# MoE down product by token: gated rows stationary, w2 moving, its sum in two alternating PSUM banks, and the last norm and store in halves

## The chip, the cores and the metric

The kernel runs on one NeuronCore of a Trainium2 chip. Its engines are TensorE (PE in the profile, with PEld for its weight loads), VectorE (DVE), ScalarE (ACT), GpSimd (POOL) and SyncE (SP, which issues all DMAs here). They run side by side and meet at semaphores. The metric is the device time of one execution in microseconds; lower is better.

## What is computed

Two transformer layers with attention and an MLP run over 4 sequences of 1024 rows with 128 features. A LayerNorm of the sum of input and result follows, then a mixture of experts (MoE) with 16 experts of inner width 64, of which each token uses 4, and a shared expert. Another LayerNorm ends it. The change lies in the MoE and the last norm:

```python
scores = jax.nn.sigmoid(xt.astype(jnp.float32) @ gate_w.T)
...
def expert_body(y, args):
    w13_e, w2_e, c_e = args
    h = _silu_and_mul(xt @ w13_e.T)
    return (y + c_e[:, None] * (h @ w2_e.T), None)
y, _ = lax.scan(expert_body, jnp.zeros_like(xt), (w13, w2, comb.T))
y = y + _silu_and_mul(xt @ w13_s.T) @ w2_s.T
...
x = _layernorm(x + _L0_ffn_ref(...), axis=-1)
```

All is float32. Every expert is computed for every token, and `comb` holds zeros where an expert was not chosen.

## The kernel before

The program is written by hand: each engine has one list of instructions, and what one engine needs of another is a wait on a semaphore (`wait_ge`, or `after`, which leaves out a wait for zero). Nothing reorders the lists, so an instruction that waits holds up all that stands behind it on its engine.

Eight attention blocks (2 layers x 4 sequences) fill the first 580 us. The MoE follows. It has 8 tiles `g` of 512 tokens (`MT`), which lie as four groups `t` of 128 tokens (`HT` = 4). Each tile has 9 stages `p` (`STAGES`): 8 pairs of experts, two experts of 64 rows on the 128 partitions, and the shared expert. `e` = 9g + p numbers all stages, 0 to 71.

In a stage PE makes the gate and the up product of a pair (`project`, L489): three float32r matmuls each, with high and low parts of weights and tokens, 512 tokens wide, into a bank of `sc`. ACT takes the Silu of the gate (L705), DVE multiplies it with the up product (L919, `up_mul`) and with the token weights of the two experts (L927, `weigh`), which gives `hx`, one of three buffers of 128 inner rows x 512 tokens. PE then makes the down product (L513, `down`). It loads the pair's w2 (inner x features) as the stationary operand and streams `hx` through it, so that the sum of all stages stands in the bank `ob` with features on partitions and tokens along the row. The profile counts a float32 matmul as two records.

PE's list in a stage is `gate_up(p + 1)`, then a piece of the next tile's preparation, then `down(p - 1)`. The preparation of tile g + 1 (`prepare`) has three parts in the bank `mab`: the transposes of the normed tokens (L435, stage 1), the router's product (L442, stage 2) and the transposes of the token weights `comb` (L449, stage 5). Between the last two DVE chooses the experts (`route`, `route_end`): L873 `biased`, L876, L880, L883, L886, L889, L891, L893, L898 and L902 `comb`, spread over stages 2 to 4 with `up_mul` and `weigh` of these stages between them.

When a tile's sum is whole, ACT copies it from `ob` to SBUF (`sum_out`, L710, in stage 1 of the next tile), PE transposes it in four pieces into `mab` (`finish` of PE, L524, stage 3), and DVE adds the tokens (`finish` of DVE, L934, stage 3), takes the statistics (L938, stage 4) and their aggregates (L943, stage 5). POOL makes the inverse deviation (L1155, L1157, the power L1160, L1163), ACT the normed rows (`norm4`, L634), and SP stores them (L277). For tile 7 there is no next tile: all this stands one behind the other at the end, and DVE does the last scaling (`normalise_last`, L952) in place of ACT. The last block's own output projection and MLP (`TAIL_AT`: L402, L407, L414, L420) run within the first two tiles of the MoE.

Of the kernel before, what the change touches and what calls it, by code (L numbers as in the profile page):

```python
# [11 lines left out]
ALU = mybir.AluOpType  # L12
# [5 lines left out]
P = 128  # L18
# [5 lines left out]
HT = TILES // 2  # L24
# [3 lines left out]
PAIRS = EXPERTS // 2  # L28
# [55 lines left out]
def program(nc, x_in, a_w, wo_w, c_w, tables, ident_in, iota_in, moe_w13, moe_w2, moe_w2s, gate_wt, gate_b, out):  # L84
    ctx = ExitStack()
    with ctx:
# [62 lines left out]
        spare = [pt[i][:].rearrange("p b h k c -> p (b h k c)") for i in range(2)]  # L149
        sg, gu = ([spare[0][:, (2 * k + i) * MT:(2 * k + i + 1) * MT] for i in range(2)] for k in range(2))  # L150
        hx = [spare[0][:, k * MT:(k + 1) * MT] for k in (4, 5, 6)]
        yt = spare[1][:, 0:MT]
        z2, *res = (spare[1][:, k * MT:(k + 1) * MT].rearrange("p (t f) -> p t f", t=HT) for k in range(1, 4))
        zt = w13[0][:, 0:MT].rearrange("p (t f) -> p t f", t=HT)

        whi, wlo = ([*(qst[0][i][:, k, j * 2 * P:(j + 1) * 2 * P] for i in range(2) for j in range(PAIRS // 2)),
# [5 lines left out]
        tb, ob, mab, mcb = ps("tb"), ps("ob"), ps("mab"), ps("mcb")  # L162
        gbank = [sc[0][:, 0:HALF], sc[1][:, 0:HALF]]
        ubank = [sc[0][:, HALF:SEQ], sc[1][:, HALF:SEQ]]
        ybank, mbank = ob, mab


        x_loaded = [sem(f"x_loaded{b}") for b in range(BATCH)]
# [17 lines left out]
        w13_loaded = sem("w13_loaded")  # L186
        xin_loaded = [sem(f"xin_loaded{i}") for i in range(2)]
        z_done, st3_done, var3_done, rstd3_done, xt_done = sem("z_done"), sem("st3_done"), sem("var3_done"), sem("rstd3_done"), sem("xt_done")
        m_filled, m_read, f_filled, f_read = sem("m_filled"), sem("m_read"), sem("f_filled"), sem("f_read")
        gate_step, route_step, comb_done = sem("gate_step"), sem("route_step"), sem("comb_done")  # L190
        score_done, wrow_stored = sem("score_done"), sem("wrow_stored")
        wb_loaded = [sem(f"wb_loaded{i}") for i in range(WB_GROUPS)]
# [2 lines left out]
        g_filled, u_filled = sem("g_filled"), sem("u_filled")  # L195
        sg_done, gu_done, hx_done = sem("sg_done"), sem("gu_done"), sem("hx_done")
        down_done = sem("down_done")
        yt_done = sem("yt_done")
        st4_done, var4_done, rstd4_done, res_done = sem("st4_done"), sem("var4_done"), sem("rstd4_done"), sem("res_done")
        out_stored = [sem(f"out_stored{i}") for i in range(2)]  # L200

# [34 lines left out]
        def _(sp):  # L236
# [75 lines left out]
            for g in range(MTILES):  # L312
# [3 lines left out]
                    load_xin(g + 4)  # L316
                if g > 0:
                    store(g - 1)
            store(MTILES - 1)
            for i in range(2):  # L320
                sp.wait_ge(out_stored[i], 16 * MTILES // 2)


        @block.tensor
        def _(pe):
# [98 lines left out]
            def prepare(g, par, i):  # L424

                if i == 0:
                    pe.wait_ge(xt_done, g + 1)
                    if g == 0:
                        pe.wait_ge(proj_drained, A_FILLS * BLOCKS)
                    if g < 2:  # L430
                        pe.wait_ge(wo_drained, 2 * (BLOCKS - 1 + g))
                    after(pe, m_read, 3 * g)
                    after(pe, f_read, g - 2)
                    for t in range(HT):
                        last = nc.tensor.transpose(mbank[:, t * P:(t + 1) * P], xt[g % 3][:, t, :], ident[:])  # L435
                elif i == 1:
                    if g == 0:
                        pe.wait_ge(moe_loaded, 16 * 6)
                    pe.wait_ge(m_read, 3 * g + 1)
                    pe.wait_ge(xlo_done, g + 1)  # L440
                    for t in range(HT):
                        last = nc.tensor.matmul(mbank[:, t * EXPERTS:(t + 1) * EXPERTS], xtt[par][:, t * P:(t + 1) * P], gwt[:],  # L442
                                                start=True, stop=True)
                else:
                    pe.wait_ge(comb_done, g + 1)
                    pe.wait_ge(m_read, 3 * g + 2)
                    after(pe, f_read, g - 1)
                    for t in range(HT):
                        last = nc.tensor.transpose(mbank[0:EXPERTS, t * P:(t + 1) * P], comb[:, t, :], ident[:])  # L449
                last.then_inc(m_filled, 1)  # L450
# [52 lines left out]
            def down(e):  # L503

                g, p, s = e // STAGES, e % STAGES, e % 3
                if p == 0:
                    pe.wait_ge(pv_drained, o_fill(BLOCKS - 1, TILES - 1) + 1)
                    after(pe, yt_done, g)
                if p < PAIRS:
                    pe.wait_ge(hx_done, PAIRS * g + p + 1)  # L510
                else:
                    pe.wait_ge(gu_done, e + 1)
                nc.tensor.matmul(ybank[:], w2e[:, p, :] if p < PAIRS else w2s[:], hx[s], start=p == 0,  # L513
                                 stop=p == PAIRS).then_inc(down_done, 1)

            def finish(g):

                pe.wait_ge(yt_done, g + 1)
                if g + 2 < MTILES:
                    pe.wait_ge(m_read, 3 * (g + 2) + 2)  # L520
                else:
                    pe.wait_ge(m_read, 3 * MTILES)
                for t in range(HT):
                    last = nc.tensor.transpose(mbank[:, t * P:(t + 1) * P], yt[:, t * P:(t + 1) * P], ident[:])  # L524
                last.then_inc(f_filled, 1)

            def moe_tile(g, par, has_next, has_prev):

                for p in range(STAGES):
                    if p + 1 < STAGES:  # L530
                        gate_up(g, par, p + 1)
                    elif has_next:
                        gate_up(g + 1, 1 - par, 0)
                    if has_next and p == (1 if has_prev else 2):
                        prepare(g + 1, 1 - par, 0)
                    if has_next and p == (2 if has_prev else 3):
                        prepare(g + 1, 1 - par, 1)
                    if has_prev and p == 3:
                        finish(g - 1)
                    if has_next and p == (5 if has_prev else 6):  # L540
                        prepare(g + 1, 1 - par, 2)
                    if STAGES * g + p in TAIL_AT:
                        stage_c(BLOCKS - 1, *C_ORDER[TAIL_AT[STAGES * g + p]][:3])
                    if STAGES * g + p >= 1:
                        down(STAGES * g + p - 1)
# [4 lines left out]
            for g in range(MTILES):  # L550
                moe_tile(g, g % 2, g + 1 < MTILES, g > 0)
            down(STAGES * MTILES - 1)
            finish(MTILES - 1)


        @block.scalar
        def _(act):
# [146 lines left out]
                after(act, gu_done, e - 1)  # L704
                nc.scalar.activation(sg[s], gbank[s], ACT.Silu).then_inc(sg_done, 1)  # L705

            def sum_out(g):
                act.wait_ge(down_done, STAGES * (g + 1))
                after(act, f_filled, g)
                nc.scalar.copy(yt[:], ybank[:]).then_inc(yt_done, 1)  # L710

            for g in range(MTILES):
                par = g % 2
                for p in range(STAGES):
                    gate_silu(g, par, p)
                    if g == 0 and p == 0:
                        copy_attention(BLOCKS - 1, TILES - 1)
                    if p == 1 and g > 0:
                        sum_out(g - 1)
                    prepared = (1, 2, 5) if g > 0 else (2, 3, 6)  # L720
                    if g + 1 < MTILES and p in prepared:
                        prepare(g + 1, 1 - par, prepared.index(p))
                    if g + 2 < MTILES and p in (4, 5):
                        norm3(g + 2, range(2 * (p - 4), 2 * (p - 4) + 2))
                    if g > 0 and p in (7, 8):
                        norm4(g - 1, range(2 * (p - 7), 2 * (p - 7) + 2))
                    if STAGES * g + p in TAIL_AT:
                        mlp_item(BLOCKS - 1, *C_ORDER[TAIL_AT[STAGES * g + p]][:3])
            sum_out(MTILES - 1)


        @block.vector
        def _(dve):
# [195 lines left out]
            def finish(g, par, part):  # L929

                if part == 0:
                    dve.wait_ge(f_filled, g + 1)
                    after(dve, res_done, g)
                    nc.vector.tensor_tensor(z2[:], mbank[:].rearrange("p (t f) -> p t f", t=HT), xt[g % 3][:], ALU.add).then_inc(f_read, 1)  # L934
                elif part == 1:
                    dve.wait_ge(f_read, g + 1)
                    for t in range(HT):
# [5 lines left out]
                        last = nc.vector.bn_aggr(mv4[:, t, :], st4[:, t, :])  # L943
                    last.then_inc(var4_done, 1)

            def normalise_last():

                g = MTILES - 1
                dve.wait_ge(out_stored[g % 2], 16 * (g // 2))
                dve.wait_ge(rstd4_done, g + 1)  # L950
                for t in range(HT):
                    last = nc.vector.tensor_scalar(res[g % 2][:, t, :], z2[:, t, :], mv4[:, t, 0:1], rs4[:, t:t + 1],  # L952
                                                   ALU.subtract, ALU.mult)
                last.then_inc(res_done, 1)
# [171 lines left out]
            for g in range(MTILES):  # L1126
                par = g % 2
                for p in range(STAGES):
# [11 lines left out]
                    if g + 3 < MTILES and p >= STAGES - 2:  # L1140
                        gather(g + 3, 1 - par, p - STAGES + 2)
                    tail(STAGES * g + p)
            for part in range(3):
                finish(MTILES - 1, (MTILES - 1) % 2, part)
            normalise_last()


        @block.gpsimd
        def _(pool):
# [15 lines left out]
            def rstd(ready, value, rs, ve, mv, tiles, done):  # L1165

                pool.wait_ge(ready, value)
                nc.gpsimd.tensor_scalar(ve[:, tiles], mv[:, tiles, 1], EPS, None, ALU.add).then_inc(ve_done, 1)
                count[0] += 1
                pool.wait_ge(ve_done, count[0])  # L1170
                nc.gpsimd.tensor_tensor(rs[:, tiles], ve[:, tiles], epsneg[:], ALU.pow).then_inc(done, 1)

            def rstd1(n, half):
                rstd(var1_done, 2 * n + half + 1, rs1, ve1, mv1, slice(half * HT, (half + 1) * HT), rstd1_done)
# [31 lines left out]
            for g in range(MTILES):  # L1206
                for p in range(STAGES):
# [3 lines left out]
                        rstd4(g - 1)  # L1211
                    if g == 0 and p in (2, 7):
                        rstd2(BLOCKS - 1, p // 7)
            rstd4(MTILES - 1)

# [53 lines left out]
```

## Time and profile before

| | us |
|---|---|
| median of 3 runs | 781.73 |
| lowest and highest | 780.0, 783.12 |
| profiled execution, its own time | 782.19 |
| its span, first to last instruction | 780.4 |
| PE busy in the span | 737.0 |
| DVE busy | 524.9 |
| ACT busy | 503.2 |

The profiled execution's time is 1.8 us above its span and 0.5 us above the median. The attention blocks take the first three quarters of the span; the first L513 record starts at 581.3 us, the last piece of the sum is done at 771.4 us, and the remaining 9 us are the last tile's norm and store. Busy time of PE is modelled at its ends and overlaps from one matmul to the next, so the chain of waits, which counts each stretch of time once, tells more of PE than its busy share. In that chain a row is a start, a duration and a line; "issue" is a time in which the engine waited for nothing that the profile shows.

### The profile page before, as it was taken

What the parts mean: (1) busy time and instruction counts of PE and PEld (TensorE: products, weight loads), DVE (VectorE), ACT (ScalarE), POOL (GpSimd) and SP (SyncE); (2) the same over time, 40 slices, a digit from 0 to 9 for tenths busy, and PEclk for the clock granted to TensorE, in tenths of its full rate; (3) what the DMA queues carried; (4) which work ended last, traced back from release to release, by engine and by line L of the source; (5) the groups of instructions that cost most, each with busy time, mean ns of one, the idle gap of its engine ahead of it and who ended that gap; (6) DMA issues with size and microseconds to landing.
All of it is one profiled execution on the core that took longest, in us unless ns stands there. A gap on an engine that the chain in (4) does not pass through costs nothing.

```text
span 780.4 us, 14979 instructions
## 1 busy us (share of the span) xinstructions
PE 737.0 (94%) x5600; PEld 583.3 (75%) x5600; DVE 524.9 (67%) x1295; ACT 503.2 (64%) x966; POOL 71.9 (9%) x134
## 2 busy tenths in 40 slices
PE   5499999999999999999999999989999999999995
PEld 3377778887887788788778878868776776666663
DVE  4357576676658676664966666587559869877775
ACT  2377676869778785977787597669735554444432
POOL 1010110100001010000001000011001111010001
PEclk9699999999999999999999999999999999999998
DMA  4904202400510240052024004400052353444550
GB/s 124 278 8 113 51 1 55 109 1 2 141 37 2 55 108 5 2 123 68 2 55 108 1 3 105 138 16 14 1 110 53 72 137 82 103 97 116 123 123 28
DMA packets 29208, 54.09 MB, mean 69 GB/s; under 512 B 4176, under 2 KB 4816, under 8 KB 29008
## 3 DMA queue, kind: packets, MB, share of 16 engines
q1 hardware_dynamic: 29136, 53.13, 27.9%
q8 instruction: 45, 0.74, 0.4%
q14 instruction: 27, 0.22, 0.1%
HBM read 25.59 MB, written 2.36 MB: 36 GB/s over the span
## 4 chain that ended last, share of the span: by engine, by line
PE 82%; ACT 6%; DVE 5%; issue 3%; DMA 1%; POOL 1%; SPq 0%; DVEq 0%; POOLq 0%; ACTq 0%
PE sc L337 13%; PE sc L489 11%; PE mcb L420 8%; PE ob L349 7%; PE tb L360 7%; PE ob L513 7%; PE tb L349 7%; PE ob L360 6%; PE mcb L414 5%; PE mab L381 3%; ACT prob L571 3%; PE mcb L402 2%; PE mab L385 1%; PE mcb L407 1%; ACT pt L563 1%
## 5 line engine op out<-in xcount | busy, mean ns | idle before, releaser
L737 DVE TENSOR_REDUCE nmax<-sc 128x1 f32<-128x1024 f32 x128 | 156.0, 1219 | 127.9 <-PE sc L337 127.5
L337 PE MATMUL sc<-kst,qst 128*128 128x512 f32 x512 | 153.0, 422 | 9.4 <-DMA qst<-parts 9.4
L571 ACT ACTIVATE prob<-sc,nmax 128x1024 f32<-128x1024 f32 x128 | 144.5, 1129 | 18.7 <-DVE nmax L737 18.7
L563 ACT COPY pt<-ob 128x512 f32<-128x512 f32 x128 | 76.1, 594 | 63.4 <-PE ob L349 62.7
L489 PE MATMUL sc<-kst,qst 128*128 128x512 f32 x256 | 104.6, 490 | 0.0
L337 PEld LDWEIGHTS sc<-kst,qst 128*128 128x128 f32 x512 | 88.6, 193 | 21.3 <-DMA qst<-parts 9.6
L349 PE MATMUL ob<-ident,prob 128*128 128x128 f32 x512 | 79.9, 279 | 8.5 <-ACT att L577 4.7
L563 ACT COPY pt<-tb 128x512 f32<-128x512 f32 x128 | 75.8, 592 | 15.9 <-PE tb L349 15.9
L349 PE MATMUL tb<-ident,prob 128*128 128x128 f32 x512 | 81.1, 281 | 4.5 <-ACT pt L563 2.4
L489 PEld LDWEIGHTS sc<-kst,qst 128*128 128x128 f32 x256 | 48.0, 188 | 35.2 <-issue 29.5
L349 PEld LDWEIGHTS ob<-ident,prob 128*128 128x128 f32 x512 | 57.4, 142 | 21.6 <-ACT prob L571 8.0
L349 PEld LDWEIGHTS tb<-ident,prob 128*128 128x128 f32 x512 | 57.8, 142 | 18.2 <-ACT prob L571 7.7
L513 PE MATMUL ob<-pt,w2e 128*128 128x512 f32 x128 | 65.9, 597 | 0.0
L360 PEld LDWEIGHTS tb<-pt,v 128*64 128x64 f32 x1024 | 55.2, 137 | 13.9 <-issue 13.8
L414 PE MATMUL mcb<-xl2r,w1r 128*128 128x512 f32 x192 | 62.7, 435 | 1.4 <-ACT hb L615 1.4
L360 PEld LDWEIGHTS ob<-pt,v 128*64 128x64 f32 x1024 | 55.2, 137 | 10.4 <-issue 10.3
L360 PE MATMUL ob<-pt,v 128*64 128x128 f32 x1024 | 63.0, 276 | 0.0
L360 PE MATMUL tb<-pt,v 128*64 128x128 f32 x1024 | 63.0, 276 | 0.0
L705 ACT ACTIVATE pt<-sc 128x512 f32<-128x512 f32 x72 | 42.1, 592 | 30.5 <-PE sc L489 30.4
L420 PE MATMUL mcb<-cw,act 128*128 128x128 f32 x512 | 60.5, 276 | 0.0
L919 DVE TENSOR_TENSOR pt<-sc,pt 128x512 f32<-128x512 f32 x72 | 49.2, 684 | 16.6 <-ACT pt L705 8.8
L420 PEld LDWEIGHTS mcb<-cw,act 128*128 128x128 f32 x512 | 59.0, 192 | 1.8 <-issue 1.2
(121 smaller groups left out, 1067.8 us busy)
## 6 DMA issues: line engine op xcount, KB each, us to landing
qst<-parts SPq DMA_DIRECT2D x64, 256.0 KB, 4.7
kst<-parts SPq DMA_DIRECT2D x64, 128.0 KB, 2.4
wb<-wrow SPq DMA_DIRECT2D x32, 256.0 KB, 4.8
prob<-wrow SPq DMA_DIRECT2D x32, 256.0 KB, 6.6
xn<-x_in SPq DMA_DIRECT2D x8, 256.0 KB, 6.1
out<-pt SPq DMA_DIRECT2D x8, 256.0 KB, 6.8
x<-x_in SPq DMA_DIRECT2D x3, 512.0 KB, 5.6
cw<-c_w SPq DMA_DIRECT2D x2, 515.0 KB, 4.9
```

Source lines behind the costliest of these rows:

```text
L337: last = nc.tensor.matmul(sc[h][:, kh * HALF:(kh + 1) * HALF], qst[par][h][:, low, qt * P:(qt + 1) * P], kst[par][h][:, kh * HALF:(kh + 1) ...
L349: last = nc.tensor.transpose(pvbank(k)[:, i * P:(i + 1) * P], prob[h][:, kt * P:(kt + 1) * P], ident[:])
L360: last = nc.tensor.matmul(pvbank(k)[h * DH:(h + 1) * DH, 0:P], v[par][:, kt, h * DH:(h + 1) * DH], ptile(n, t)[:, h, kt, :], start=kt == 0 ...
L414: last = nc.tensor.matmul(mcb[:], w1r[:, w, c * P:(c + 1) * P], xl2r[:, xs, :], start=(w, xs) == (0, 0), stop=xs == 1)
L420: last = nc.tensor.matmul(mcb[:, t * P:(t + 1) * P], act2[:, k, t * P:(t + 1) * P], cw[:, C_W2 + k * P:C_W2 + (k + 1) * P], start=k == 0, ...
L489: last = nc.tensor.matmul(bank[:], w[p][:, cols], xs[par], start=first, stop=end)
L513: nc.tensor.matmul(ybank[:], w2e[:, p, :] if p < PAIRS else w2s[:], hx[s], start=p == 0, stop=p == PAIRS).then_inc(down_done, 1)
L563: nc.scalar.copy(ptile(n, u // HEADS)[:, h, 4 * fill:4 * fill + 4, :], pvbank(k)[:].rearrange("p (k c) -> p k c", c=P)).then_inc(pv_draine ...
L571: nc.scalar.activation(prob[h][:], sc[h][:], ACT.Exp, bias=nmax[:, u % 4:u % 4 + 1], accum_out=rowsum[:, par, u:u + 1]).then_inc(exp_done, 1)
L705: nc.scalar.activation(sg[s], gbank[s], ACT.Silu).then_inc(sg_done, 1)
L737: nc.vector.tensor_reduce(nmax[:, u % 4:u % 4 + 1], sc[h][:], AX.X, ALU.max, negate=True).then_inc(max_done, 1)
L919: nc.vector.tensor_tensor(dst, ubank[s], sg[s], ALU.mult).then_inc(gu_done, 1)
```

## The change

The down product is turned round. The stationary operand is now `hx`, 128 tokens at a time, and the moving one is the pair's w2, 128 features wide. So one matmul of 512 columns per stage becomes four of 128 columns, each with a weight load of its own, and the sum stands with tokens on partitions. It needs no transpose any more: `sum_out` of ACT and `finish` of PE are gone, and DVE adds the tokens right from the sum's bank. That bank alternates, `tb` for even tiles and `ob` for odd ones. The first matmul of stage 0 alone has `start` set; the other three groups of columns in the bank rely on that. Waits on `yt_done` and `f_filled` fall away; PE's first down product of a tile waits for DVE's add of the tile two before (`f_read`), and DVE's add for `down_done`. The last tile is added, normed and stored in two halves of two token groups each, with `rstd` in place of `rstd4`, which leaves out the negated mean.

```diff
-        ybank, mbank = ob, mab
+        ybank, mbank = (tb, ob), mab
...
-            store(MTILES - 1)
+            for half in range(2):
+                g, tiles = MTILES - 1, slice(half * LAST_HALF, (half + 1) * LAST_HALF)
+                sp.wait_ge(res_done, g + 1 + half)
+                sp.dma_start(out_v[g // 2, g % 2][:, tiles], res[g % 2][:, tiles]).then_inc(out_stored[g % 2], 16)
...
                 if p == 0:
                     pe.wait_ge(pv_drained, o_fill(BLOCKS - 1, TILES - 1) + 1)
-                    after(pe, yt_done, g)
+                    after(pe, f_read, g - 1)
...
-                nc.tensor.matmul(ybank[:], w2e[:, p, :] if p < PAIRS else w2s[:], hx[s], start=p == 0,
-                                 stop=p == PAIRS).then_inc(down_done, 1)
-
-            def finish(g):
-
-                pe.wait_ge(yt_done, g + 1)
...
                 for t in range(HT):
-                    last = nc.tensor.transpose(mbank[:, t * P:(t + 1) * P], yt[:, t * P:(t + 1) * P], ident[:])
-                last.then_inc(f_filled, 1)
+                    last = nc.tensor.matmul(ybank[g % 2][:, t * P:(t + 1) * P], hx[s][:, t * P:(t + 1) * P],
+                                            w2e[:, p, :] if p < PAIRS else w2s[:], start=(p, t) == (0, 0), stop=(p, t) == (PAIRS, HT - 1),
+                                            skip_group_check=True)
+                last.then_inc(down_done, 1)
...
-            def sum_out(g):
-                act.wait_ge(down_done, STAGES * (g + 1))
-                after(act, f_filled, g)
-                nc.scalar.copy(yt[:], ybank[:]).then_inc(yt_done, 1)
...
                 if part == 0:
-                    dve.wait_ge(f_filled, g + 1)
+                    dve.wait_ge(down_done, STAGES * (g + 1))
                     after(dve, res_done, g)
-                    nc.vector.tensor_tensor(z2[:], mbank[:].rearrange("p (t f) -> p t f", t=HT), xt[g % 3][:], ALU.add).then_inc(f_read, 1)
+                    nc.vector.tensor_tensor(z2[:], ybank[g % 2][:].rearrange("p (t f) -> p t f", t=HT), xt[g % 3][:], ALU.add).then_inc(f_read, 1)
...
+            def finish_last(half):
+
+                g, tiles = MTILES - 1, slice(half * LAST_HALF, (half + 1) * LAST_HALF)
+                if half == 0:
+                    dve.wait_ge(down_done, STAGES * MTILES)
+                    dve.wait_ge(res_done, g)
+                nc.vector.tensor_tensor(z2[:, tiles], ybank[g % 2][:].rearrange("p (t f) -> p t f", t=HT)[:, tiles],
+                                        xt[g % 3][:, tiles], ALU.add).then_inc(f_read, 1)
+                dve.wait_ge(f_read, g + 1 + half)
...
-            normalise_last()
+            for half in range(2):
+                finish_last(half)
+            for half in range(2):
+                normalise_last(half)
...
-            rstd4(MTILES - 1)
+            for half in range(2):
+                rstd(var4_done, MTILES + half, rs4, ve4, mv4, slice(half * LAST_HALF, (half + 1) * LAST_HALF), rstd4_done)
```

The first place is PE's list in stages 2 and 3 of a tile with a neighbour on either side (here tile 4), from the router's product on. In the names `pt0` is the memory in which `hx` lies, `pt1` that of the copied sum, `kst` and `qst` hold the split weights and tokens. Before:

```order
L442 MATMUL mab<-gwt,xl1 128x16 x4
L513 MATMUL ob<-pt0,w2e 128x512
L489 MATMUL sc0<-kst00,qst01 128x512 x2
L489 MATMUL sc0<-parts0,qst01 128x512
...
L524 MATMUL mab<-ident,pt1 128x128 x4
L513 MATMUL ob<-pt0,w2e 128x512
L489 MATMUL sc1<-kst00,qst01 128x512 x2
```

And with the change, where the lines have moved by one:

```order
L443 MATMUL mab<-gwt,xl1 128x16 x4
L514 MATMUL tb<-w2e,pt0 128x128 x4
L489 MATMUL sc0<-kst00,qst01 128x512 x2
L489 MATMUL sc0<-parts0,qst01 128x512
...
L514 MATMUL tb<-w2e,pt0 128x128 x4
L489 MATMUL sc1<-kst00,qst01 128x512 x2
```

The four transposes L524 are gone from between the router's product and the transposes of `comb`, and each down product is four matmuls of 128 columns at the same place in the list.

The second place is the end of DVE's list, the last tile. Before:

```order
L919 TENSOR_TENSOR pt0<-sc1,pt0 128x512
L934 TENSOR_TENSOR pt1<-mab,xt1 128x512
L938 BN_STATS st4<-pt1 128x6 x4
L943 BN_AGGR mv4<-st4 128x2 x4
L952 TENSOR_SCALAR pt1<-pt1,mv4,rs4 128x128 x4
```

With the change:

```order
L900 TENSOR_TENSOR pt0<-sc1,pt0 128x512
L933 TENSOR_TENSOR pt1<-ob,xt1 128x256
L937 BN_STATS st4<-pt1 128x6 x2
L941 BN_AGGR mv4<-st4 128x2 x2
L933 TENSOR_TENSOR pt1<-ob,xt1 128x256
L937 BN_STATS st4<-pt1 128x6 x2
L941 BN_AGGR mv4<-st4 128x2 x2
L951 TENSOR_SCALAR pt1<-pt1,mv4,rs4 128x128 x4
```

The add reads the sum's bank `ob` in place of the transposed copy in `mab`, and add, statistics and aggregates come in two halves ahead of the scaling.

The third place is the end of POOL's list, the last tile's inverse deviation. Before:

```order
L1155 TENSOR_SCALAR ve4<-mv4 128x4
L1157 TENSOR_SCALAR nm4<-mv4 128x4
L1160 TENSOR_TENSOR rs4<-ve4,epsneg 128x4
L1163 TENSOR_TENSOR nm4<-nm4,rs4 128x4
L86 UNCONDITIONAL_BRANCH
```

With the change:

```order
L1168 TENSOR_SCALAR ve4<-mv4 128x2
L1171 TENSOR_TENSOR rs4<-ve4,epsneg 128x2
L1168 TENSOR_SCALAR ve4<-mv4 128x2
L1171 TENSOR_TENSOR rs4<-ve4,epsneg 128x2
L86 UNCONDITIONAL_BRANCH
```

Two instructions that made the negated mean are gone, and the other two come twice, with two columns each.

## Rows read from the trace of the kernel before

**Rows 1.** Busy time by stretch: stretch, its length, PE, PEld, DVE, ACT, POOL, PEclk, DMA.

```profile
660.00:680.00 20.00, 19.96 (x85) 13.69 (x84) 15.96 (x50) 8.61 (x19) 3.36 (x8) 1.00 0.44 106
```

**Rows 2.** Chain of waits within tile 3: start us, us, engine, tile, line, records.

```profile
664.61 0.86 PE ob L513 x2
665.47 1.39 PE sc L489 x6
...
667.70 0.95 PE ob L513 x2
...
670.04 0.44 PE mab L524 x4
...
674.96 0.04 issue
675.00 0.60 PE mab L449 x4
```

**Rows 3.** Timeline of the same tile: start us, us, engine, line, in brackets idle before.

```profile
668.28 0.23 DVE L873 TENSOR_TENSOR biased<-score,gb 128x64 f32<-128x64 f32 x1 [0.44 <-ACT score L650]
...
672.08 0.68 DVE L934 TENSOR_TENSOR pt<-mab,xt 128x512 f32<-128x512 f32 x1
...
674.72 0.23 DVE L902 SCALAR_TENSOR_TENSOR comb<-wsel,winv 128x64 f32<-128x64 f32 x1
...
675.00 0.32 PEld L449 LDWEIGHTS mab<-ident,comb 128*16 128x16 f32 x4 [0.46 <-DVE comb L902]
```

**Rows 4.** Chain of waits, end of the last block and first tiles of the MoE.

```profile
568.19 3.57 PE mcb L420 x32
571.76 1.39 PE sc L489 x6
...
590.32 1.02 DVE xn L814 x4
...
591.48 0.63 PE mcb L407 x4
...
635.70 3.57 PE mcb L420 x32
```

**Rows 5.** Timeline of tile 2, stages 5 and 6: a weigh and its down product.

```profile
653.68 0.69 DVE L927 TENSOR_TENSOR pt<-prob,pt 128x512 f32<-128x512 f32 x1
...
654.80 0.42 PEld L513 LDWEIGHTS ob<-pt,w2e 128*128 128x128 f32 x2
```

**Rows 6.** Timeline of the end, after the last down product.

```profile
771.38 0.59 ACT L710 COPY pt<-ob 128x512 f32<-128x512 f32 x1 [1.91 <-PE ob L513]
...
772.71 0.69 DVE L934 TENSOR_TENSOR pt<-mab,xt 128x512 f32<-128x512 f32 x1 [3.16 <-PE mab L524]
773.43 0.87 DVE L938 BATCH_NORM_STATS2 st<-pt 128x6 f32<-128x128 f32 x4
774.34 0.38 DVE L943 BATCH_NORM_AGGREGATE mv<-st 128x2 f32<-128x6 f32 x4
774.81 0.23 POOL L1155 TENSOR_SCALAR ve<-mv 128x4 f32<-128x4 f32 x1 [8.62 <-DVE mv L943]
...
775.31 1.04 POOL L1160 TENSOR_TENSOR rs<-ve,epsneg 128x4 f32<-128x4 f32 x1
...
776.80 1.11 DVE L952 TENSOR_SCALAR pt<-pt,mv,rs 128x128 f32<-128x128 f32 x4 [2.08 <-POOL nm L1163]
```

**Rows 7.** Timeline of POOL at the start, two halves one behind the other.

```profile
5.11 1.04 POOL L1171 TENSOR_TENSOR rs<-ve,epsneg 128x4 f32<-128x4 f32 x1
6.13 0.23 POOL L1168 TENSOR_SCALAR ve<-mv 128x4 f32<-128x4 f32 x1
6.44 1.04 POOL L1171 TENSOR_TENSOR rs<-ve,epsneg 128x4 f32<-128x4 f32 x1
```

**Rows 8.** Tile `out` from 700 us on: five stores of 256 KB.

```profile
DMA to landing us min/median/max: 2.0/6.4/7.2
```

**Rows 9.** DMA issues from 581 us on: KB each, median us to landing.

```profile
wrow<-combt SPq DMA_DIRECT2D x7, 32.0 KB, 1.6
```

More of the change, by code:

```diff
@@ L151, in program @@
         hx = [spare[0][:, k * MT:(k + 1) * MT] for k in (4, 5, 6)]
-        yt = spare[1][:, 0:MT]
         z2, *res = (spare[1][:, k * MT:(k + 1) * MT].rearrange("p (t f) -> p t f", t=HT) for k in range(1, 4))
+        LAST_HALF = HT // 2
         zt = w13[0][:, 0:MT].rearrange("p (t f) -> p t f", t=HT)
@@ L188, in program @@
         z_done, st3_done, var3_done, rstd3_done, xt_done = sem("z_done"), sem("st3_done"), sem("var3_done"), sem("rstd3_done"), sem("xt_done")
-        m_filled, m_read, f_filled, f_read = sem("m_filled"), sem("m_read"), sem("f_filled"), sem("f_read")
+        m_filled, m_read, f_read = sem("m_filled"), sem("m_read"), sem("f_read")
         gate_step, route_step, comb_done = sem("gate_step"), sem("route_step"), sem("comb_done")
@@ L197, in program @@
         down_done = sem("down_done")
-        yt_done = sem("yt_done")
         st4_done, var4_done, rstd4_done, res_done = sem("st4_done"), sem("var4_done"), sem("rstd4_done"), sem("res_done")
@@ L318, in _ @@
                     store(g - 1)
-            store(MTILES - 1)
+            for half in range(2):
+                g, tiles = MTILES - 1, slice(half * LAST_HALF, (half + 1) * LAST_HALF)
+                sp.wait_ge(res_done, g + 1 + half)
+                sp.dma_start(out_v[g // 2, g % 2][:, tiles], res[g % 2][:, tiles]).then_inc(out_stored[g % 2], 16)
             for i in range(2):
-                sp.wait_ge(out_stored[i], 16 * MTILES // 2)
+                sp.wait_ge(out_stored[i], 16 * (MTILES // 2 + i))
         @block.tensor
@@ L432, in prepare @@
                     after(pe, m_read, 3 * g)
-                    after(pe, f_read, g - 2)
                     for t in range(HT):
@@ L446, in prepare @@
                     pe.wait_ge(m_read, 3 * g + 2)
-                    after(pe, f_read, g - 1)
                     for t in range(HT):
@@ L512, in down @@
                     pe.wait_ge(gu_done, e + 1)
-                nc.tensor.matmul(ybank[:], w2e[:, p, :] if p < PAIRS else w2s[:], hx[s], start=p == 0,
-                                 stop=p == PAIRS).then_inc(down_done, 1)
-            def finish(g):
-                pe.wait_ge(yt_done, g + 1)
[L519 to L522, printed above, removed]
                 for t in range(HT):
-                    last = nc.tensor.transpose(mbank[:, t * P:(t + 1) * P], yt[:, t * P:(t + 1) * P], ident[:])
-                last.then_inc(f_filled, 1)
+                    last = nc.tensor.matmul(ybank[g % 2][:, t * P:(t + 1) * P], hx[s][:, t * P:(t + 1) * P],
+                                            w2e[:, p, :] if p < PAIRS else w2s[:], start=(p, t) == (0, 0), stop=(p, t) == (PAIRS, HT - 1),
+                                            skip_group_check=True)
+                last.then_inc(down_done, 1)
             def moe_tile(g, par, has_next, has_prev):
@@ L537, in moe_tile @@
                         prepare(g + 1, 1 - par, 1)
-                    if has_prev and p == 3:
-                        finish(g - 1)
                     if has_next and p == (5 if has_prev else 6):
@@ L552, in _ @@
             down(STAGES * MTILES - 1)
-            finish(MTILES - 1)
         @block.scalar
@@ L717, in _ @@
                         copy_attention(BLOCKS - 1, TILES - 1)
-                    if p == 1 and g > 0:
-                        sum_out(g - 1)
                     prepared = (1, 2, 5) if g > 0 else (2, 3, 6)
@@ L728, in _ @@
                         mlp_item(BLOCKS - 1, *C_ORDER[TAIL_AT[STAGES * g + p]][:3])
-            sum_out(MTILES - 1)
         @block.vector
@@ L944, in finish, with normalise_last @@
                     last.then_inc(var4_done, 1)
-            def normalise_last():
+            def finish_last(half):
[6 more added lines that the diff above has]
+                dve.wait_ge(f_read, g + 1 + half)
+                for t in range(half * LAST_HALF, (half + 1) * LAST_HALF):
+                    last = nc.vector.bn_stats(st4[:, t, :], z2[:, t, :])
+                last.then_inc(st4_done, 1)
+                dve.wait_ge(st4_done, g + 1 + half)
+                for t in range(half * LAST_HALF, (half + 1) * LAST_HALF):
+                    last = nc.vector.bn_aggr(mv4[:, t, :], st4[:, t, :])
+                last.then_inc(var4_done, 1)
+            def normalise_last(half):
                 g = MTILES - 1
-                dve.wait_ge(out_stored[g % 2], 16 * (g // 2))
-                dve.wait_ge(rstd4_done, g + 1)
-                for t in range(HT):
+                if half == 0:
+                    dve.wait_ge(out_stored[g % 2], 16 * (g // 2))
+                dve.wait_ge(rstd4_done, g + 1 + half)
+                for t in range(half * LAST_HALF, (half + 1) * LAST_HALF):
                     last = nc.vector.tensor_scalar(res[g % 2][:, t, :], z2[:, t, :], mv4[:, t, 0:1], rs4[:, t:t + 1],
@@ L1142, in _ @@
                     tail(STAGES * g + p)
-            for part in range(3):
-                finish(MTILES - 1, (MTILES - 1) % 2, part)
-            normalise_last()
+            for half in range(2):
+                finish_last(half)
+            for half in range(2):
+                normalise_last(half)
         @block.gpsimd
@@ L1170, in rstd @@
                 pool.wait_ge(ve_done, count[0])
-                nc.gpsimd.tensor_tensor(rs[:, tiles], ve[:, tiles], epsneg[:], ALU.pow).then_inc(done, 1)
+                nc.gpsimd.tensor_tensor(rs[:, tiles], ve[:, tiles], epsneg[:, 0:tiles.stop - tiles.start], ALU.pow).then_inc(done, 1)
             def rstd1(n, half):
```

## The prediction

> **What bounds the kernel now.** I read the busy time by stretch first, since the change touches only the MoE and the end. In a stretch of 20 us amid the MoE, PE is busy for all but 0.04 us at a granted clock of 1.00, which is the upper of its two levels, while DVE, next in line, has 4 us free [rows 1]. So a PE microsecond saved or added there looks like a microsecond of the kernel. A modelled busy time hides short gaps, though, so I went on to the chain of waits within one tile. A plain stage is 0.86 us of down product and 1.39 us of gate and up products [rows 2]. From the end of the router's product at 667.70 the chain counts 7.26 us of PE work to 674.96, then 0.04 us of "issue", then the transposes of the token weights, which take 0.60 us where a group of four hidden behind other work takes 0.44 [rows 2]. The timeline tells why: their weight load had been idle for 0.46 us until DVE's `comb` [rows 3]. DVE starts that routing at 668.28 after a short idle time, shows no idle time from there to `comb` at 674.72, and has the add L934 within it [rows 3]. So in this window, from the router's product to the transposes of `comb`, PE and DVE are level, and DVE ends last by a hair. There are five such windows: tiles 2 to 6. In tile 1 PE carries 3.57 us of the last block's MLP in the same stretch, as much as the string in [rows 4], and is late by itself. Tile 7 has no next tile to route.
>
> **The down product.** Before, two records of 512 columns, 0.86 us a stage. After, eight records of 128 columns, each with a weight load. The trace has that very shape: L420 keeps activations stationary and streams 128 columns of weights in float32, and a string of 32 records takes 3.57 us, 0.1116 each, once right behind gate and up products at 635.70; and what follows a string at 571.76 is an undisturbed 1.39 us [rows 4]. So entry and exit cost nothing there, and eight records make 0.89 us, 0.0325 us more a stage. Lower bound: the same columns at the old rate, 0.86, no change. Upper bound: one badly hidden load a stage, 0.09 us, as after the router's product, whose matmuls of 16 columns leave little to hide a load under and where the down product takes 0.95 [rows 2]. I take 0.0325, the row of the same shape. Of the 72 down products, three come before 591.48, where PE waits for DVE's normed rows anyway [rows 4]; 15 lie in the five windows, three each. The other 54 (16 up to the first window, six between one window and the next four times, 14 at the end) lie on the path: 54 x 0.0325 = **+1.75 us**.
>
> **The transposes of the sum.** Eight groups of four, 0.44 us each hidden [rows 2]. One is in the tail, below. Five stand in the windows, between the router's product and `comb`. Without it PE has 7.26 - 0.44 + 3 x 0.0325 = 6.92 us there, but `comb` still comes 7.3 us after the window's start: DVE does the same instructions, and the add from `ob` or `tb` is the one that was made from `mab`. PE waits 0.38 us in place of 0.04, and the window gains nothing. Only those of tiles 1 and 7 are gained: **-0.88 us**.
>
> **ACT's copies and the waits.** Seven of eight copies, 0.59 us each as in the last tile [rows 6], go from ACT, which is busy for 8.6 of 20 us [rows 1]; gain nothing, and if ACT were short it would be 4 us at most. DVE's add waits for the sum's last matmul now, two stages earlier, and behind it stand the next `up_mul` and `weigh`: no loss. PE's first down product of a tile waits for an add two tiles back: none. The load of the down product needs `hx` now; the closest I find, a weigh that ends at 654.37 and a load at 654.80, leaves 0.43 us [rows 5]. The loop comes to 1.75 - 0.88 = **+0.87 us**, a small loss.
>
> **The end.** From ACT's copy at 771.38 to the end of the scaling at 777.91 it is 6.53 us [rows 6]. Copy and transposes (to 772.71) go. After: the add of half the columns, an estimate of 0.42 us, between half the row and the whole (0.35 to 0.69); two statistics of four, 0.46; two aggregates, 0.22; hand-offs of 0.03, 0.04 and 0.09 as the rows show [rows 6]: POOL starts at 1.26. From its first instruction to the power it is 0.31 us [rows 7]. The power of two columns isn't in the trace: at most the 1.04 us of four, at least the 0.23 us of a plain POOL instruction; I take half of what lies above that, 0.63. The second half is ready on DVE at 2.34, so POOL takes it up at 2.43, or right after the first power if that is later, as it did at 6.13 [rows 7]. With 0.63: 2.43 + 0.31 + 0.63 + 0.09 = 3.46, and half of the scaling row, 0.60 with its end, makes 4.06. With 1.04 it is 4.65, with 0.23 3.66. The gain is 6.53 - 4.06 = **-2.47 us**, from 1.88 to 2.87. The first half is scaled by the time, in the gap. SP issues two stores; the first is under way before the second is issued, and behind them is only the final wait. A store of 256 KB lands in 2.0 us at best [rows 8], 32 KB in 1.6 [rows 9]: I take **-0.2 us** for half, from -0.5 to +0.3 if the first is still in the second's way.
>
> **Sum.** 0.87 - 2.47 - 0.2 = -1.8 us on the profiled execution's 782.19, 780.4. That execution lies 0.46 us above the median of 781.73, so I name 780.0 us. Most of the change's PE saving is given back, and what is left is the end.
>
> **Rivals.**
> *PE pays out in the windows.* If `comb` came earlier, by DVE finding less in its way there, each window gained up to 0.34 us, five of them 1.7: 778.2. For it: windows are level to 0.04 us [rows 2]. Against: DVE runs without a break from 668.28 to `comb` with the same list [rows 3].
> *Slower: weight loads come to light.* Place: the first of the eight loads in each stage, behind a gate and up product. Price: 0.09 us a stage [rows 2], 54 x 0.09 = 4.9, and the end's 2.7 is overrun: 784.8. The change is a loss from 0.033 us a stage more than I take, and by over 0.5% from 0.106. Against it stand entry and exit of the L420 strings [rows 4].
> *Every load comes to light.* If none of the eight ran beside a matmul, each record would take its 0.107 us (0.86 / 8) twice: 54 x 0.86 = 46 us more, 826. The 32 loads in 3.57 us rule it out [rows 4]. The Trainium skill would have it so: "TensorE: Matmul & The Clock Gate", Part 3: Packing small matmuls — row/col tiling, lets a load overlap a running matmul only where the two use different row groups, and all loads here use all rows. By that rule it is 826 us; the trace disagrees for this shape, with 0.1116 us a record.
> *The power doesn't shrink and the stores queue:* 0.87 - 1.88 + 0.3 = -0.7, 781.0, within my own case.
>
> **How the numbers follow.** My case 0.74, the windows' gain 0.10, the first load 0.11, every load 0.01, and 0.04 for what I don't see, of either sign. My case alone reaches from 777.5 (-0.88 - 2.87 - 0.5, no cost of the down product) to 782.0 (0.05 us a stage, least gain at the end). The runs shown lie between 780.0 and 783.12, and a difference of under 0.5%, 3.9 us, can hardly be told from none. Toward the first-load case I reach to 783.0. Within 0.5% is likely: my case all but wholly, the windows' gain (-0.45%) mostly, and the first load (+0.4%) in good part. Faster 0.10, same 0.84, slower 0.06.
>
> **What the profile after would show.** The down product's group of eight at 0.89 us in the chain, 0.95 to 0.98 if the first load shows. The idle time of the `comb` transposes' load grown from 0.46 to about 0.8 us in five tiles, while the window stays at 7.3; if it stays at 0.46 and the window shrinks, the windows' rival holds. ACT without the copy. From the last matmul's end to the last scaling's about 4.1 us, with POOL's power of two columns near 0.63. The forecast is wrong if a down product waits for `hx`, if a stage takes over 2.35 us, or if the end shrinks by less than 1.9 us.

## The result and the profile after

| | before | after |
|---|---|---|
| median of 20 runs, us | 781.81 | 780.03 |
| lowest to highest | 780.0 to 783.21 | 778.29 to 781.18 |
| profiled execution, own time | 782.19 | 781.18 |
| its span | 780.4 | 779.4 |

The ratio is 0.9977, with a 95% interval of 0.997 to 0.9985: 1.8 us less, a quarter of a per cent. The two profiled executions differ by only 1.0 us, because the attention blocks, which the change doesn't touch, ended at another time. So I compare the profiles from a common point of the program: the transposes L407 (L409 with the change) that end the stretch of tile 0 in which PE waits for DVE, 591.48 us before [rows 4]. These are rows of the chain of waits after, at that point, at the MLP string in tile 1, and at the last down products:

```profile
592.29 0.63 PE mcb L409 x4
...
616.09 3.73 PE mcb L422 x32
...
770.31 2.69 PE ob L514 x24
```

Before, the chain's last down products were these:

```profile
768.76 2.59 PE ob L513 x6
```

From 592.29 to the end of the last matmul, at 773.00, it is 180.71 us after. Before, it was 179.87, from 591.48 to 771.35. I call this stretch the loop; it lost 0.84 us. Then the end, in the timeline after (start, duration, engine, line, in brackets the idle time before):

```profile
771.93 1.06 PE L514 MATMUL ob<-w2s,pt 128*128 128x128 f32 x8
773.03 0.42 DVE L933 TENSOR_TENSOR pt<-ob,xt 128x256 f32<-128x256 f32 x1 [1.93 <-PE ob L514]
773.49 0.49 DVE L937 BATCH_NORM_STATS2 st<-pt 128x6 f32<-128x128 f32 x2
774.01 0.25 DVE L941 BATCH_NORM_AGGREGATE mv<-st 128x2 f32<-128x6 f32 x2
...
774.34 0.23 POOL L1168 TENSOR_SCALAR ve<-mv 128x2 f32<-128x2 f32 x1 [7.01 <-DVE mv L941]
...
774.66 0.71 POOL L1171 TENSOR_TENSOR rs<-ve,epsneg 128x2 f32<-128x2 f32 x1
...
775.46 0.23 POOL L1168 TENSOR_SCALAR ve<-mv 128x2 f32<-128x2 f32 x1
...
775.77 0.71 POOL L1171 TENSOR_TENSOR rs<-ve,epsneg 128x2 f32<-128x2 f32 x1
776.11 1.37 SPq L321 DMA_DIRECT2D out<-pt  x2
776.52 0.60 DVE L951 TENSOR_SCALAR pt<-pt,mv,rs 128x128 f32<-128x128 f32 x2 [0.43 <-POOL rs L1171]
```

The last scaling ends at 777.12, 4.12 us after the last matmul. Before, it was 6.56 us, from 771.35 to 777.91 [rows 6]. The span ends 2.28 us later, before 2.49. (The span is known to 0.1 us, so this last difference is no better than that.) So: +0.84 - 2.44 - 0.21 = -1.8 us.

Now the window in tile 3, in the chain after, which answers to [rows 2]:

```profile
666.72 1.39 PE sc L489 x6
668.12 0.82 PE mab L443 x8
668.93 0.02 issue
668.96 0.23 ACT gth L636
...
671.50 0.69 DVE pt L908
...
673.30 0.68 DVE pt L915
673.98 0.61 DVE pt L900
...
675.94 0.23 DVE comb L883
676.17 0.04 issue
676.22 0.60 PE mab L449 x4
676.82 0.89 PE ob L514 x8
```

The chain has left PE: from the router's product to `comb` it now runs through ACT's tanh and DVE's list, with the add L915 of the tile before in it. The window, from the router product's end at 668.94 to 676.22, is 7.28 us; it was 7.30 (667.70 to 675.00). The timeline shows how long PE stands there now, to be read beside [rows 3]:

```profile
669.50 0.22 DVE L854 TENSOR_TENSOR biased<-score,gb 128x64 f32<-128x64 f32 x1 [0.44 <-ACT score L639]
...
676.22 0.32 PEld L449 LDWEIGHTS mab<-ident,comb 128*16 128x16 f32 x4 [0.79 <-DVE comb L883]
676.22 0.60 PE L449 MATMUL mab<-ident,comb 128*16 128x128 f32 x4 [0.36 <-DVE comb L883]
```

The weight load of the `comb` transposes is idle for 0.79 us, before 0.46, and PE itself for 0.36 us, where the trace of before had none in the bracket. Over the whole MoE, the waits of after read (us in total, number of times, longest):

```profile
PEld mab L449 <- DVE comb L883: 4.2, 6, 0.8
...
PE mab L449 <- DVE comb L883: 1.8, 5, 0.4
```

Five places, 1.8 us: most of what five of the eight groups of transposes took, 2.2 us, has become PE's wait for DVE.

### The profile page after: what moved, and what is told of

It reads as the page before. It is cut to its first block, busy times and chain, and to the rows that moved or that the text cites. A ratio compares the mean times of both kernels' runs of the same rounds, so it can differ in the third digit from the quotient of the medians.

```text
span 779.4 us, 15757 instructions
## 1 busy us (share of the span) xinstructions
PE 736.4 (94%) x6000; PEld 618.6 (79%) x6000; DVE 524.9 (67%) x1296; ACT 497.9 (64%) x958; POOL 72.5 (9%) x134
## 4 chain that ended last, share of the span: by engine, by line
PE 80%; DVE 8%; ACT 6%; issue 3%; DMA 1%; SPq 0%; POOL 0%; DVEq 0%; POOLq 0%; ACTq 0%
PE sc L339 13%; PE sc L489 10%; PE ob L351 8%; PE tb L362 8%; PE mcb L422 8%; PE tb L351 7%; PE ob L362 6%; PE mcb L416 6%; PE ob L514 3%; PE mab L383 3%; PE tb L514 3%; ACT prob L560 3%; PE mcb L404 2%; PE mab L387 1%; DVE pt L908 1%
## 5 line engine op out<-in xcount | busy, mean ns | idle before, releaser
L339 PE MATMUL sc<-kst,qst 128*128 128x512 f32 x512 | 153.5, 423 | 10.5 <-DMA qst<-parts 10.5
L339 PEld LDWEIGHTS sc<-kst,qst 128*128 128x128 f32 x512 | 88.9, 194 | 22.5 <-DMA qst<-parts 10.7
L489 PE MATMUL sc<-kst,qst 128*128 128x512 f32 x256 | 85.1, 413 | 0.0
L422 PEld LDWEIGHTS mcb<-cw,act 128*128 128x128 f32 x512 | 58.9, 192 | 2.2 <-issue 1.5
L422 PE MATMUL mcb<-cw,act 128*128 128x128 f32 x512 | 60.5, 277 | 0.0
L1168 POOL TENSOR_SCALAR ve<-mv 128x4 f32<-128x4 f32 (+1 forms) x34 | 10.6, 310 | 498.2 <-DVE mv L787 251.0
L600 ACT ACTIVATE th<-mcb,b1s 128x512 f32<-128x512 f32 x64 | 45.0, 702 | 17.5 <-PE mcb L416 17.1
```

What stands on the lines that cost most here:

```text
L339: last = nc.tensor.matmul(sc[h][:, kh * HALF:(kh + 1) * HALF], qst[par][h][:, low, qt * P:(qt + 1) * P], kst[par][h][:, kh * HALF:(kh + 1) ...
L422: last = nc.tensor.matmul(mcb[:, t * P:(t + 1) * P], act2[:, k, t * P:(t + 1) * P], cw[:, C_W2 + k * P:C_W2 + (k + 1) * P], start=k == 0, ...
L489: last = nc.tensor.matmul(bank[:], w[p][:, cols], xs[par], start=first, stop=end)
L600: nc.scalar.activation(th[c % 2][:], mcb[:], ACT.Tanh, bias=b1s[:, c:c + 1], scale=GELU_HALF).then_inc(tanh_done, 1)
```

## The experiments

The kernel before ran beside each of the seven on the same chip, but there were two chips: "after, again", "transposes outside it" and the last row ran where the kernel before had a median of 781.36 us, the other four where it had 781.78. So medians are compared across rows by their ratios only. "Add early" has five executions, the others eleven or twelve. Since the effects are of some tenths of a per cent, the table gives beside the times the intervals of the profile: from the start of the tile-0 transposes (L407, L409 or L411) to the last matmul's end, from there to the end of the last scaling, and from there to the end of the span.

| run | median us | ratio to before, 95% interval | loop us | end us | store us |
|---|---|---|---|---|---|
| before | 781.81 | | 179.87 | 6.56 | 2.49 |
| after | 780.03 | 0.9977 (0.997 to 0.9985) | 180.71 | 4.12 | 2.28 |
| after, again | 779.69 | 0.9982 (0.9973 to 0.9991) | 180.80 | 4.12 | 2.27 |
| product by token alone | 780.88 | 0.9992 (0.9982 to 1.0002) | 180.61 | 4.69 | 2.51 |
| halves alone | 780.4 | 0.9983 (0.9973 to 0.9994) | 179.83 | 5.45 | 2.27 |
| transposes back in the window | 780.54 | 0.9984 (0.9973 to 0.9995) | 181.38 | 4.12 | 2.26 |
| transposes outside it | 783.7 | 1.0021 (1.0011 to 1.0031) | 183.79 | 4.12 | 2.32 |
| add early | 777.04 | 0.995 (0.9932 to 0.9967) | 177.94 | 4.12 | 2.32 |
| add early, transposes in the window | 780.19 | 0.999 (0.9981 to 0.9999) | 181.04 | 4.11 | 2.28 |

**The full change once more.**

> The full change once more, for its trace and times on the same chip as the runs beside it: ratio 0.9977 against before, windows of 7.3 us, 4.1 us from the last matmul to the last scaling.

It shows how far the intervals repeat: 180.71 and 180.80 for the loop, 4.12 twice for the end. The tile-0 transposes begin at 589.61 in this profile, at 592.29 in the other. The first 590 us vary by more than the change is worth, and what follows repeats to 0.1 us in these two.

**Product by token alone.**

```diff
-        LAST_HALF = HT // 2
+        LAST_HALF = HT
...
-            for half in range(2):
+            for half in range(1):
```

(and so at each loop over halves, and in the last wait of SP)

> The change without its halves: down product by token and no copy or transposes, the last tile added, normed and stored whole. My account: the loop loses 0.87 us (54 stages at 0.0325, two groups of transposes gained); the end loses the copy and the transposes (1.33 us) and the two instructions of the negated mean (0.55 us), so -1.0 us against before, ratio 0.9987, and about 0.8 us above the full change. Rival, that transposes gone from the five windows are gained too: -2.7 us, ratio 0.9965. Rival, that each stage pays 0.09 us for a first weight load: +3.9 us, ratio 1.005.

0.9 us less, ratio 0.9992, which the times alone can't tell from no change. The intervals can: the loop is at 180.61, as in the full change, and the end at 4.69, 1.87 us shorter than before. The product turned round is thus a loss in the loop and a gain at the end. Neither the rival of -2.7 us nor that of +3.9 holds.

**Halves alone.**

```diff
-            normalise_last()
+            for half in range(2):
+                finish_last(half)
+            for half in range(2):
+                normalise_last(half)
...
-            rstd4(MTILES - 1)
+            for half in range(2):
+                rstd(var4_done, MTILES + half, rs4, ve4, mv4, slice(half * LAST_HALF, (half + 1) * LAST_HALF), rstd4_done)
```

Here `finish_last` adds from `mbank` after the transposes; SP stores in halves too.

> The kernel before with only its last add, norm and store in halves; copy and transposes stay. My account: the loop is as before; from the transposes' end to the last scaling's end 4.1 us in place of 5.2, and a store of half the size, 0.2 us: -1.3 us, ratio 0.9983. Rival, that the halves only queue on POOL: -0.5 us or less, ratio 0.9994 or more.

Ratio 0.9983, as expected: the loop is that of before, 179.83, the end 1.11 us shorter and the store 0.22. This simplest part of the change gives 1.4 us of its 1.8. What the turned product adds to it is the difference between this row and the full change: 0.88 us lost in the loop and 1.33 gained at the end, some 0.4 us in all.

**Transposes back in the window, and outside it.**

```diff
+            def extra(g):
+
+                pe.wait_ge(m_read, min(3 * (g + 1) + 2, 3 * MTILES))
+                for t in range(HT):
+                    nc.tensor.transpose(mbank[:, t * P:(t + 1) * P], w2e[:, t, :], ident[:])
+
...
+                    if has_prev and p == 3:
+                        extra(g)
```

The second kernel has `p == 7`, behind the transposes of `comb`, and waits for one `m_read` more.

> The full change, with four transposes of a weight tile (result unused) put back in PE's stage 3 of tiles 1 to 7, where the transposes of the sum stood. My account: PE has 0.38 us to spare in five of the seven places, so these cost 0.06 us each, the other two 0.44: 1.2 us above the full change, ratio against before 0.9992. Rival, that PE sets the pace everywhere: 7 x 0.44 = 3.1 us above, ratio 1.0017.

> The full change, with the same four unused transposes in PE's stage 7 of tiles 1 to 7, behind the transposes of comb and so outside the windows. My account: PE sets the pace there, each group costs its 0.44 us: 3.1 us above the full change, ratio against before 1.0017, where the same work in stage 3 costs 1.2. Rival, that PE has time to spare there too: within 0.5 us of the full change, ratio 0.998.

The same seven groups cost 0.67 us of the loop in stage 3 and 3.08 us in stage 7, which is 7 x 0.44. By the ratios they are 0.9984 and 1.0021. Where the work stands decides what it costs, and in stage 3 of the tiles with a window PE has the time. These are rows of the chain of the first, in tile 3:

```profile
665.60 0.80 PE mab L443 x8
666.40 0.99 PE ob L514 x8
667.38 1.39 PE sc L489 x6
668.78 0.44 PE mab L523 x4
...
673.78 0.53 PE mab L449 x4
```

From 666.40 to 673.78 it is 7.38 us, all PE. So PE and DVE are level again, at 0.1 us above the window of the full change, and the transposes of `comb` give 0.07 back (0.53 for 0.60). From one router's product to the next it is 22.81 to 22.83 us in these tiles, and 22.80 to 22.83 in the full change, so in the windows the added transposes cost nothing. I had expected 1.2 us, 0.06 a window and twice 0.44, so the windows are 0.3 us of what is missing. Tile 1 has the other part: the MLP string L422, 3.73 us at 616.09 in the full change, is 3.57 here. In the full change PE came to it early and waited 0.16 us; put back, the transposes fill this wait as well.

```profile
613.34 0.44 PE mab L523 x4
613.77 3.57 PE mcb L422 x32
```

**The add early.** If DVE's list is what sets the window, shortening it there must bring PE's saving out. The sum of the tile before is whole at the end of PE's stage 0 now, so DVE can add it in stage 1, where it waits for ACT.

```diff
-            LAST = {3: [0], 4: [1], 5: [2]}
+            LAST = {4: [1], 5: [2]}
...
+                    if g > 0 and p == 1:
+                        finish(g - 1, 1 - par, 0)
                     if g + 1 < MTILES:
                         for what, k in (NEXT if g > 0 else FIRST_NEXT).get(p, []):
```

> The full change, and DVE's add of the tile before stands in stage 1 ahead of the low part, out of the routing in stages 2 to 4. My account, that DVE's routing sets the five windows: the comb comes 0.6 us earlier, PE ends last in the windows, each shrinks by 0.38 us and the transposes of comb by up to 0.16 us more: 1.9 to 2.7 us less than the full change, ratio against before 0.9943 to 0.9953; the weight load of the comb transposes waits for nothing. Rival, that PE or something else than DVE's throughput sets the windows: as the full change, ratio 0.9977.

The loop falls by 2.77 us against the full change, a little over the 1.9 to 2.7 that I expected, and is 1.93 us below that of the kernel before. At a ratio of 0.995 (0.9932 to 0.9967) this kernel, 777.04 us, is faster than both. In its timeline of tile 3 the add stands in DVE's wait for ACT, and PE shows no wait for `comb` any more:

```profile
662.03 0.68 DVE L915 TENSOR_TENSOR pt<-tb,xt 128x512 f32<-128x512 f32 x1
...
664.53 0.69 DVE L889 TENSOR_TENSOR parts<-mab,kst 128x512 fp32r<-128x512 f32 x1 [1.82 <-ACT xl L633]
...
672.83 0.22 DVE L883 SCALAR_TENSOR_TENSOR comb<-wsel,winv 128x64 f32<-128x64 f32 x1
...
673.11 0.35 PEld L449 LDWEIGHTS mab<-ident,comb 128*16 128x16 f32 x4 [0.22 <-DVE comb L883]
```

DVE still had 1.82 us idle before L889. In one point the expectation missed: the weight load should have waited for nothing, and it still stood idle for 0.22 us until `comb`. That wait lies beside PE's other work, but it tells that DVE isn't far behind. And the chain of the same tile is PE from end to end:

```profile
665.60 0.80 PE mab L443 x8
666.40 0.99 PE ob L514 x8
...
673.31 0.44 PE mab L449 x4
673.75 0.89 PE ob L514 x8
```

From 666.40 to 673.31 it is 6.91 us, and the `comb` transposes take 0.44: together 7.35 for 7.88 before this move, 0.53 us a window, 2.65 for five. I expected 0.38 to 0.54 each.

**The add early, and transposes in the window.**

> DVE's add in stage 1 and the four unused transposes in PE's stage 3. My account: with the add gone from the routing PE ends last in the windows, so now all seven groups cost 0.44 us: 3.1 us above the run with the add alone moved, where without the move they cost 1.2. Rival, that the windows have PE time to spare for another reason: 1.2 us above it.

The loop goes from 177.94 to 181.04, 3.10 us where 7 x 0.44 is 3.08; the ratio from 0.995 to 0.999. In the chain of tile 3 the window is PE's from end to end and goes from 6.91 to 7.36 us, the price of one group:

```profile
667.78 0.99 PE ob L514 x8
...
675.14 0.44 PE mab L449 x4
```

Tile 1 is the exception: there the group costs 0.28 us, as it fills the wait of the MLP string again, and the other six make the rest, 0.47 us each. The same instructions at the same place that cost 0.67 us while DVE set the window cost 3.10 once it doesn't. That settles the cause: it was DVE's routing, with the add in it, that took what the removed transposes should have given.

## Why the prediction was right, step by step

Forecast were 780.0 us, and 780.03 came. To the hundredth that is luck: the interval of the ratio alone is 1.2 us wide. But the terms can be read one by one from the profiles, and they agree, but for two small misses: the transposes of tile 1 and POOL's power.

- **The down product** was sized at 0.89 us a stage from another line with the same shape. After, the chain has 0.89 for each group of eight records, with entry and exit that show nothing. Only directly behind the router's product is it 0.99, as it was 0.95 there before [rows 2]; in the full change that lies under DVE's time. The rivals with loads that come to light fall: eight loads of 0.192 us each by their records, on all rows, and their eight matmuls took 0.89 us together. So the rule of the Trainium skill that I weighed ("TensorE: Matmul & The Clock Gate", Part 3: Packing small matmuls — row/col tiling), that a load overlaps a running matmul only where the row groups differ, doesn't hold for this shape. The same section of the Trainium skill also has a load pulled ahead when it goes to the background weight buffer, which that rival left out; the overlap in the trace agrees with it, though no row here shows the buffer.
- **The windows** gained nothing, as forecast: 7.28 us for 7.30. PE's idle time of 0.36 us (0.38 forecast) and the load's 0.79 (0.8) were hit, and moving the add alone shows DVE as the cause. The rival that PE pays out in the windows, 1.7 us, falls with it.
- **The two groups outside** were a small miss. I counted 0.44 us for tile 1 as gained, as "PE is late by itself" there. The profile after shows 3.73 us for its MLP string in place of 3.57, so 0.16 us were given back to a new wait. It is for DVE, by the timelines: in the five profiles that have it, the string's first load starts 0.11 or 0.12 us after the end of DVE's last activations for it (615.88 and 615.99 us here), and where transposes stand ahead of the string it comes 0.34 us or more after it, with no wait. No run moves those activations in DVE's list. The same wait is part of why the run with transposes back in the window came 0.5 us under my figure.
- **The loop** was forecast at +0.87 and came at +0.84 and +0.93; it agrees better than the step on tile 1 deserves: with the 0.16 us there it should have been +1.03, and the five windows, each 0.01 or 0.02 us shorter than before, give 0.07 of that back. The rest lies about within the 0.1 us to which profiles repeat.
- **The end** was forecast at -2.47 and came at -2.44. Within it the power of two columns, which no row showed, was sized at 0.63 and measured 0.71; the hand-off from POOL back to DVE, taken at 0.09, was 0.04 and hides most of that. The add of half the columns was 0.42, as estimated.
- **The store** was forecast at -0.2 and is -0.21, to the 0.1 us of the span; the two stores of 128 KB land in 1.8 us in the median, for 2.0 us at best before [rows 8]:

```profile
out<-pt SPq DMA_DIRECT2D x2, 128.0 KB, 1.8
```

## What to carry to other kernels

Work taken from the engine that is busy nearly all the time is worth its time only where no other engine's list ends at the same moment; look in each stretch for the second-latest, and by how much it is second (here 0.04 us). What the first engine then waits for is the next thing to move: the removed transposes were worth nothing in five windows until one DVE instruction was put into an idle place two stages earlier. And where an effect is smaller than the scatter of whole runs, compare profiles from a common point of the program on.

## What was not expected of the hardware

POOL's power goes from 1.04 us for four columns to 0.71 for two. A line through these two points, which is an estimate, has 0.165 us a column on 0.38 that a split pays twice.

The time up to the common point, nearly all of it in blocks that no kernel here changes, ended between 589.54 and 592.59 us over the nine profiles, while the 180 us behind it repeat to 0.1 in the kernel that was profiled twice. Much of this scatter goes with the granted clock of TensorE early in the execution. From 30 to 40 us its mean is 0.59 to 0.67 of the upper of its two levels in the four profiles that reach the point last (591.48 us or later) and 0.85 to 0.94 in the five that reach it first (590.97 or earlier). In the 10 us before, in which PE was busy for 1.2 to 1.7 us, it is 0.54 to 0.67 in all nine. No run here changes the clock alone, so this is a relation that the profiles show, and not a cause.
